# Query and key rows of a relative-position attention layer made by projections of four heads, in place of a round trip through HBM

**Trace summary.** One profiled execution on the slowest core, in us unless ns is written; L12 is line 12 of the kernel. 1 busy time (PEld: TensorE's weight loads), 2 busy tenths in 40 slices (PEclk: granted clock), 3 DMA queues, 4 the chain that ended last, 5 costly groups with the idle time before them and its releaser, 6 DMA issues.

```text
span 1037.1 us, 17944 instructions
## 1 busy us (share of the span) xinstructions
PE 842.9 (81%) x4844; PEld 540.1 (52%) x4844; DVE 724.3 (70%) x2101; ACT 654.1 (63%) x1158; POOL 132.9 (13%) x355
## 2 busy tenths in 40 slices
PE   2478877988789878988789878889789897998856
PEld 0354544554456545655456545555456554665535
DVE  5267656876677668678588767777687785777844
ACT  3357656676675657666676757766576675756543
POOL 5101000230101201211011301111012200101000
PEclk9979889999899999999999998999999998999988
DMA  6899999999899999999999999999999998999700
GB/s 128 267 333 325 336 340 346 340 333 334 296 346 315 298 344 316 351 310 327 327 320 337 322 354 302 345 317 325 338 318 340 318 351 299 338 316 349 277 1 21
DMA packets 89010, 316.32 MB, mean 305 GB/s; under 512 B 15729, under 2 KB 17393, under 8 KB 72561
## 3 DMA queue, kind: packets, MB, share of 16 engines
q1 hardware_dynamic: 85968, 314.96, 91.1%
q10 hardware_dynamic: 2976, 0.66, 0.3%
HBM read 165.88 MB, written 149.68 MB: 304 GB/s over the span
## 4 chain that ended last, share of the span: by engine, by line
PE 41%; DMA 24%; DVE 13%; issue 9%; ACT 9%; SPq 3%; DVEq 0%; ACTq 0%; POOL 0%; POOLq 0%
DMA q_rows<-q_split 15%; PE act_ps L1135 10%; PE pv_ps L1153 9%; DMA raw<-raw 7%; PE act_ps L1107 7%; PE ac_ps L1119 5%; ACT raw L604 4%; DVE score L805 3%; PE aux_ps L1038 3%; DVE score L815 2%; SPq L371 2%; PE aux_ps L1026 2%; ACT prob_t L612 2%; DVE stats L722 2%; PE aux_ps L1009 1%
## 5 line engine op out<-in xcount | busy, mean ns | idle before, releaser
L612 ACT ACTIVATE prob_t<-act_ps 128x512 f32<-128x512 f32 x512 | 288.6, 603 | 173.9 <-PE act_ps L1135 165.9
L604 ACT ACTIVATE raw<-act_ps 128x512 f32<-128x512 f32 x512 | 271.5, 609 | 161.4 <-PE act_ps L1107 157.3
L815 DVE TENSOR_SCALAR score<-score,row_max 128x512 f32<-128x512 f32 x512 | 242.9, 494 | 173.6 <-PE ac_ps L1119 133.1
L1135 PE MATMUL act_ps<-ident,score 128*128 128x128 f32 x2048 | 305.8, 284 | 57.0 <-DVE score L815 47.5
L805 DVE CUSTOM_DVE_ANT_0 score<-ac_ps,score 128x512 f32<-128x512 f32 x512 | 340.5, 684 | 11.0 <-DMA score<-raw 11.0
L1135 PEld LDWEIGHTS act_ps<-ident,score 128*128 128x128 f32 x2048 | 248.2, 146 | 168.6 <-issue 100.8
L1119 PE MATMUL ac_ps<-k_rows,q_rows 128*128 128x512 f32 x512 | 239.5, 499 | 18.7 <-DVE row_max L805 18.0
L1107 PE MATMUL act_ps<-pos_rows,q_rows 128*128 128x512 f32 x512 | 171.8, 439 | 56.5 <-DMA q_rows<-q_split 56.3
L1107 PEld LDWEIGHTS act_ps<-pos_rows,q_rows 128*128 128x128 f32 x512 | 95.5, 201 | 141.2 <-issue 85.4
L1153 PE MATMUL pv_ps<-prob_t,v_cols 128*32 128x512 f32 x1024 | 142.7, 633 | 0.8 <-ACT prob_t L612 0.8
L1119 PEld LDWEIGHTS ac_ps<-k_rows,q_rows 128*128 128x128 f32 x512 | 95.9, 198 | 50.2 <-DVE row_max L805 35.4
(11 more groups left out here) (117 smaller groups left out, 565.2 us busy)
## 6 DMA issues: line engine op xcount, KB each, us to landing
raw<-raw SPq DMA_DIRECT2D x256, 513.0 KB, 6.0
score<-raw SPq DMA_DIRECT2D x128, 1024.0 KB, 8.8
q_rows<-q_split SPq DMA_DIRECT2D x128, 128.0 KB, 7.5
q_split<-split SPq DMA_DIRECT2D x32, 256.0 KB, 5.8
k_rows<-k_split SPq DMA_DIRECT2D x256, 32.0 KB, 6.6
k_split<-split SPq DMA_DIRECT2D x16, 256.0 KB, 6.9
x_prep<-L_attn_x SPq DMA_DIRECT2D x8, 256.0 KB, 5.4
x_post<-L_attn_x SPq DMA_DIRECT2D x7, 256.0 KB, 6.6
```

What stands on the lines that cost most here:

```text
L604: nc.scalar.activation(raw[:, k % 2, it, 1:ROW], act_ps[it][:], ACT.Copy).then_inc(raw_copied, 1)
L612: nc.scalar.activation(prob_t[:, prob_slot((k - LAG_EXP) % H), jt, :], act_ps[jt][:], ACT.Exp, scale=SCALE).then_inc(exp_done, 1)
L815: nc.vector.tensor_scalar(s, s, row_max[:, c:c + 1], None, ALU.subtract).then_inc(shifted_max, 1)
L1135: last = nc.tensor.transpose(act_ps[jt][:, it * P:(it + 1) * P], score[:, slot, it, jt * P:(jt + 1) * P], ident[:])
```

**Starting point.**

| | before |
|---|---|
| median of 3 runs | 1040.81 us (1032.04 to 1041.26) |
| the profiled execution, its span | 1038.85 us, 1037.1 us |
| TensorE busy (weight loads beside it) | 842.9 us, 81% (540.1 us, 52%) |
| VectorE busy | 724.3 us, 70% |
| ScalarE busy | 654.1 us, 63% |
| GpSimd busy | 132.9 us, 13% |
| TensorE granted clock, mean | 0.952 |
| moved by DMA | 316.32 MB, mean 305 GB/s |
| first and last raw-score matmul start | 32.7 us, 967.4 us |
| chain that ended last: PE, DMA, DVE, ACT | 41%, 24%, 13%, 9% |
| of it the loads of `q_rows` | 15% |

**Task.**

```python
x = x + attn(layernorm(x))          # x: 8 x 512 x 128 f32, 16 heads of width 8
x = x + ffn(layernorm(x))

# attn
xn = (x - mu) * rsqrt(var + EPS) * gamma + beta
q, k, val = (xn @ Wq + bq), (xn @ Wk + bk), (xn @ Wv + bv)   # each reshaped (b, s, H, HD)
p = (pe @ Wpos).reshape(s, H, HD)
AC = einsum('bihd,bjhd->bhij', q + u, k)
BD = relative_shift(einsum('bihd,jhd->bhij', q + v, p))
attn = softmax((AC + BD) / sqrt(d), axis=-1)
out = einsum('bhij,bjhd->bihd', attn, val).reshape(b, s, d) @ Wf + bf

# ffn
h = gelu(einsum('btd,hd->bth', x, absmean(W_fc)))    # absmean: weights to -1, 0, 1
return einsum('bth,dh->btd', layernorm(h, ln_w, ln_b), absmean(W_proj))
```

**Patch.** The weight columns of q, k and the position projection are laid out so that one projection gives 128 rows: four copies (the products of parts) of the 8 dimensions of four heads. A group of four heads is projected at a time, so a batch has four query and four key projections, and the rows stand where the scores want them. ScalarE writes the hi part of all rows (rounded by the tile's type), and VectorE makes the lo part of the rows that want it, reading the same bank. For keys ScalarE also keeps the full values of the lo rows in `k_full`. `k_rows` now holds one tile for each head of a group, with zeros in the rows of the other three; one transfer from SBUF to SBUF of every fourth row of `k_group` fills a head's rows. The position rows are placed likewise once, by four transfers. The tensors `q_split`, `k_split` and `p_split` in HBM, `split` in SBUF and GpSimd's subtractions are gone. The uses of `aux_ps` are scheduled anew.

```diff
-BANK_USES = [(1, "start", "tern", "gamma"), (4, "start", "tern", "fc_t"), (5, "start", "tern", "proj_t"),
-             (1, "start", "vals", "v"), (3, "start", "tail", "h0"), (4, "start", "tail", "h1"),
-             (5, "start", "tail", "h2"), (6, "start", "tail", "h3"), (6, "end", "post", "sums"), (7, "start", "tail", "proj"),
-             (8, "start", "prep", "xn_t"), (9, "start", "prep", "q"), (10, "start", "post", "heads"),
-             (10, "end", "post", "attn_out"),
-             (11, "start", "prep", "k"), (12, "start", "post", "x2_t"), (13, "start", "post", "fc0"),
-             (13, "end", "post", "fc1"), (14, "end", "post", "fc2"), (15, "end", "post", "fc3")]
-PREP_USES = [name for _, _, work, name in BANK_USES if work == "prep"]
-PROLOGUE_USES = ["pos"] + PREP_USES + ["v"]
+BANK_USES = [(1, "start", "tern", "gamma"), (1, "start", "vals", "v"), (2, "start", "rows", "q1"),
+             (3, "start", "tail", "h0"), (3, "end", "tail", "h1"), (4, "start", "rows", "k1"), (4, "end", "tern", "fc_t"),
+             (4, "end", "tail", "h2"), (5, "start", "tern", "proj_t"), (5, "start", "tail", "h3"), (6, "start", "rows", "q2"),
+             (6, "end", "post", "sums"), (7, "start", "tail", "proj"), (8, "start", "rows", "k2"), (9, "start", "rows", "q3"),
+             (10, "start", "post", "heads"), (10, "end", "post", "attn_out"), (11, "start", "rows", "k3"),
+             (12, "start", "post", "x2_t"), (12, "end", "prep", "xn_t"), (13, "start", "post", "fc0"),
+             (13, "end", "post", "fc1"), (14, "start", "prep", "q0"), (14, "end", "post", "fc2"), (15, "start", "prep", "k0"),
+             (15, "end", "post", "fc3")]
+GROUP_AT = {step: name for step, _, _, name in BANK_USES if name[0] in "qk"}
+PROLOGUE_USES = ["xn_t", "q0", "k0", "v"]
 PROLOGUE = -1
 N_POST_W = 2 + 2 * FT
-N_PREP_W = 10
+N_PREP_W = 7
...
-        q_rows = sb("q_rows", [P, RING, S], F32R)
-        k_rows = sb("k_rows", [P, RING, S], F32R)
+        qv_rows = sb("qv_rows", [P, 2, S], F32R)
+        qu_rows = sb("qu_rows", [P, GROUPS, S], F32R)
+        k_group = sb("k_group", [P, 2, S], F32R)
+        k_full = sb("k_full", [P, S])
+        k_rows = sb("k_rows", [P, GROUP, S], F32R)
         pos_rows = sb("pos_rows", [P, H, S], F32R)
...
             def load_x(b):
                 if not (isinstance(b, int) and b == 0):
-                    sp.wait_ge(k_stored, b * 32)
+                    sp.wait_ge(aux_free, bank_index(b - 2, "xn_t") + 1)
                 sp.dma_start(x_prep[:], at(x, b).rearrange("(p t) d -> p t d", p=P)).then_inc(x_loaded, 16)
 
-            def store_split(b, kinds):
-
-                for kind in kinds:
-                    sp.wait_ge(split_lo, b * 3 + kind + 1)
-                    for part in range(2):
-                        row = (2 * kind + part) * HD
-                        rows = at(q_dram, b)[:, row:row + HD, :] if kind < 2 else at(k_dram, b)[:, :, part, :]
-                        sp.dma_start(rows, split[:, kind, part, :].bitcast(F32)
-                                     ).then_inc(q_stored if kind < 2 else k_stored, 16)
-
-            def load_q(b, k):
-
-                slot = k // 2 % RING
-                sp.wait_ge(q_stored, b * 64 + 64)
-                n = b * H + k
-                if not (isinstance(n, int) and n < 2 * RING):
-                    sp.wait_ge(content_done, (n - 2 * RING + 2) * T)
-                for i in range(2):
-                    sp.dma_start(q_rows[64 * i:64 * i + 64, slot, :].bitcast(F32),
-                                 at(q_dram, b)[k + i].unsqueeze(1).to_broadcast([4 * HD, 2, S])).then_inc(q_loaded[slot], 16)
-
             def load_k(b, k):
 
-                slot = k % RING
-                if k == 0:
-                    sp.wait_ge(k_stored, b * 32 + 32)
-                n = b * H + k
+                n = unit(b, k, 1)
+                if n is None:
+                    return
+                i = (k - 1) % GROUP
+                g = turn(b, k, 1, GROUP)
+                if i == 0:
+                    sp.wait_ge(k_ready, g + 1)
                 if not (isinstance(n, int) and n < RING):
                     sp.wait_ge(content_done, (n - RING + 1) * T)
-                for part in range(2):
-                    row = 64 * (k % 2) + 2 * HD * part
-                    sp.dma_start(k_rows[row:row + 2 * HD, slot, :].bitcast(F32),
-                                 at(k_dram, b)[k].rearrange("d r m -> (d r) m")).then_inc(k_loaded[slot], 16)
+                sp.dma_start(k_rows[i:P:GROUP, i, :].bitcast(F32),
+                             k_group[i:P:GROUP, (k - 1) // GROUP % 2, :].bitcast(F32)).then_inc(k_loaded[i], 16)
 
             load_x(0)
             for dst, src in ((wq_sb, wq), (wk_sb, wk), (wv_sb, wv)):
                 sp.dma_start(dst[:], src).then_inc(prep_w_loaded, 16)
             sp.dma_start(bv_all[:], bv.partition_broadcast(P)).then_inc(prep_w_loaded, 16)
 
-            sp.wait_ge(pos_lo, 1)
-            for part in range(2):
-                sp.dma_start(p_dram[:, :, part, :], split[:, 0, part, :].bitcast(F32)).then_inc(pos_stored, 16)
-            sp.wait_ge(pos_stored, 2 * 16)
+            sp.wait_ge(pos_lo, 2 * GROUPS)
             sp.wait_ge(zeroed_pool, 1)
-            for unit_row in range(2):
-                for part in range(2):
-                    row = 64 * unit_row + 2 * HD * (2 + part)
-                    sp.dma_start(pos_rows[row:row + 2 * HD, unit_row:H:2, :].bitcast(F32),
-                                 p_dram[unit_row:H:2].rearrange("h d r m -> (d r) h m")).then_inc(pos_loaded, 16)
-            store_split(0, (0, 1, 2))
+            for i in range(GROUP):
+                sp.dma_start(pos_rows[i:P:GROUP, i:H:GROUP, :].bitcast(F32), pos_group[i:P:GROUP].bitcast(F32)).then_inc(pos_loaded, 16)
...
-                    if has_units(b):
-                        if k % 2 == 0 and k + 2 < H:
-                            load_q(b, k + 2)
-                        elif k + 2 == H and has_prep(b):
-                            load_q(b + 1, 0)
-                        load_k(b, k)
+                    load_k(b, k)
...
-            def lo_parts(b, kinds=(0, 1, 2)):
-                for kind in kinds:
-                    use = (None, "q", "k")[kind]
-                    pool.wait_ge(split_full, b * 4 + kind + 2)
-                    if use:
-                        pool.wait_ge(aux_free, bank_index(b - 1, use) + 1)
-                    lo = split[:, kind, 1, :]
-                    nc.gpsimd.tensor_tensor(lo, lo.bitcast(F32), split[:, kind, 0, :].bitcast(F32),
-                                            ALU.subtract).then_inc(split_lo, 1)
...
-            act.wait_ge(aux_filled, bank_index(PROLOGUE, "pos") + 1)
-            nc.scalar.activation(pos_full, aux_ps[:], ACT.Copy).then_inc(pos_split, 1)
-            nc.scalar.activation(split[:, 0, 0, :], aux_ps[:], ACT.Copy).then_inc(aux_free, 1)
+            for g in range(GROUPS):
+                act.wait_ge(pos_done, g + 1)
+                nc.scalar.activation(pos_group[:, g, :], act_ps[g][:], ACT.Copy).then_inc(pos_hi, 1)
...
-            def prep_split(b, use, kind, bias, last=True):
-
-                act.wait_ge(aux_filled, bank_index(b - 1, use) + 1)
-                if not (isinstance(b, int) and b == 0):
-                    act.wait_ge(*((q_stored, b * 64) if use == "q" else (k_stored, b * 32)))
-                else:
-                    act.wait_ge(pos_stored, 2 * 16)
-                nc.scalar.activation(split[:, kind, 1, :].bitcast(F32), aux_ps[:], ACT.Identity, bias=bias).then_inc(split_full, 1)
-                hi = nc.scalar.activation(split[:, kind, 0, :], aux_ps[:], ACT.Identity, bias=bias)
-                hi.then_inc(aux_free if last else split_full, 1)
-
-            act.wait_ge(setup, 2)
+            def query_rows(body, b, g):
+
+                act.wait_ge(aux_filled, bank_index(body, f"q{g}") + 1)
+                nc.scalar.activation(qv_rows[:, g % 2, :], aux_ps[:], ACT.Identity, bias=bqv_g[:, g:g + 1]).then_inc(q_hi, 1)
+                nc.scalar.activation(qu_rows[:, g, :], aux_ps[:], ACT.Identity, bias=bqu_g[:, g:g + 1]).then_inc(q_hi, 1)
+
+            def key_rows(body, b, g):
+
+                act.wait_ge(aux_filled, bank_index(body, f"k{g}") + 1)
+                G = b * GROUPS + g
+                if not (fixed(G) and G < 1):
+                    act.wait_ge(k_ready, G)
+                nc.scalar.activation(k_full[:], aux_ps[:], ACT.Identity, bias=bk_lo_g[:, g:g + 1], scale=lo_strip).then_inc(k_hi, 1)
+                if not (fixed(G) and G < 2):
+                    act.wait_ge(content_done, (G - 1) * (GROUP * T))
+                nc.scalar.activation(k_group[:, g % 2, :], aux_ps[:], ACT.Identity, bias=bk_g[:, g:g + 1]).then_inc(aux_free, 1)
+
+            act.wait_ge(setup, 7)
             prep_sqrt(0)
             prep_xn_t(0)
-            prep_split(0, "q", 0, bqu_c, last=False)
-            prep_split(0, "q", 1, bqv_c)
-            prep_split(0, "k", 2, bk_c)
```

(158 more changed lines are left out.)

22 lines of the change are left out of this document (4 added, 18 removed).

**After the run.** The kernel now needs 4.6% more time.

The kernel with the change takes 1085.86 us (median of 4 runs, 1082.69 to 1087.80), the kernel before on the same chip 1038.67 us: ratio 1.0462, 95% interval 1.0403 to 1.0520. It is slower by 4.6%. The profiled execution has a span of 1080.9 us.

The account below looks back on a forecast made before the run. Transfers bound the kernel first, TensorE right behind, then TensorE. A batch falls from 117 to 114 us, 24 us over eight; with a 4 us earlier start, 1040 - 28 = 1012 us, likeliest 1008, range 968 to 1050.

Parts of the forecast that it names:

- Two limits lie close together, the transfers first.: Steady 112 us stretch: transfers hold the 16 DMA engines 98% of the time, TensorE right behind, busy 95.4 us.
- The 56 us of waits are sure to go, 7 us a batch.: TensorE's waits for query rows: all 56 us go, 7 us in each batch.
- TensorE becomes the limit; with about 4 us of handoffs a batch takes 114 us.: Whole batch: TensorE's work goes from about 100 to 110 us; with handoffs 114, 3 us less than before.
- Three more of each are 10.4 us a batch.: TensorE: three more query projections (two matmuls of 1.08 us each) and key projections (two of 0.66) add 10.4 us a batch.
- Neither reaches the limit: Added passes a batch: ten on ScalarE, 7 us, and twelve on VectorE, 8 us, leave both engines below the limit.
- Some 4 us earlier start.: Prologue: loses the first query rows' split, store and load, gains position work on VectorE, and starts some 4 us earlier.
- The other side: Added projections wait in TensorE's chain; 10.4 us a batch outweigh 7 removed: about 1067 us; slower by over 1%, chance 0.21.

**Why the prediction was wrong.**

**Main cause.** The change trades 29 MB of transfers for work in order on TensorE, VectorE and ScalarE in every batch. With only the stores and loads of the query rows (the query trip) taken out of the kernel before, its first three batches got 30.4 us shorter and the last 5.8, and the four between (476.4 and 477.8 us) did not. These four follow the engines and not those transfers: with the change they grew by 37.2 us and TensorE's busy time by 38.0, of which 36.1 are the projections, with its idle time unchanged (68.7 and 67.8 us). The kernel before with the six more projections a batch alone is 3.8% slower (3.0 to 4.5%); the change with the added projections cut to 8 columns is 2.8% slower than before, with the added hi and lo passes cut 1.75%, with both cut 1.0%. The uncut change is 4.6% slower. The passes cut are those of three groups of heads in four: nine of the twelve added a batch on VectorE, and twelve on ScalarE, where the change adds ten. The length of the added work thus costs 3.6 points, give or take 0.9. Taking the query trip out of the kernel before gives 2.3% by itself, so the change lost 6.9 points beside that gain, and 3.3 of them stay open.

**"Two limits lie close together, the transfers first."** Wrong for most of the run. The DMA engines' share of 98% was read as a limit. Without the query trip the steady batches take 119.4 us instead of 119.1, at a share of 0.88 instead of 0.98: the share did not show transfers that something waits for. What the submission queue itself waited for was a better sign: 283.5 and 95.6 us, its two longest waits in the trace of before, were for ScalarE's copies of raw scores, and 30.0 us for the landing of a raw write.

```profile
SPq L416 <- ACT raw L604: 283.5, 192, 5.0
SPq L415 <- ACT raw L604: 95.6, 38, 5.4
...
SPq L425 <- DMA raw<-raw: 30.0, 22, 3.2
```

**"The 56 us of waits are sure to go, 7 us a batch."** The waits went, the time did not. The total was spread evenly over eight batches, but 38 us of it lie in the others and only 18.6 in batches 3 to 6, 4.65 us each, and 17.3 of these at the four turns of the loop, which runs once a batch. There VectorE stands about 5 us for nothing that the profile shows, and TensorE now waits for VectorE. In the kernel before without the query trip the same happens, and TensorE's busy time for the same matmuls rose by 5.9 us besides, at a granted clock of 0.95 for 0.97. The turn in the kernel after, from its timeline (start, us, engine, line; in brackets the idle time before):

```profile
512.46 0.73 PE L1107 MATMUL act_ps<-pos_rows,qv_rows 128*128 128x512 f32 x2
...
516.46 0.69 DVE L820 COPY hid<-aux_ps 128x512 f32<-128x512 f32 x1 [5.51 <-issue]
...
518.08 1.11 PE L1137 MATMUL act_ps<-ident,score 128*128 128x128 f32 x4 [4.88 <-DVE score L805]
```

No query row is waited for, and TensorE stands 4.88 us all the same, until VectorE has come back after 5.51.

**"TensorE becomes the limit; with about 4 us of handoffs a batch takes 114 us."** This is the step that failed, and it set the sign. TensorE at 110 us of work was right (445.79 / 4 = 111.4 measured), but 4 us of idle time were assumed, without a source, for a batch that had 17 (68.7 / 4) and still has 17 (67.8 / 4). The prediction's own numbers, 117 us a batch with 100 of work and 7 of waits for query rows, left 10 us of other idle time, which gives 120 us and a slower kernel. And even the 7 did not go in the steady batches: with the query trip alone taken out of the kernel before, they kept 16 of their 17 us of idle time ((477.8 - 413.64) / 4). The forecast work plus the old idle time is 110 + 17 = 127 us, where 128.4 was measured.

**"Three more of each are 10.4 us a batch."** Nearly right: 73.0 us in all by the two lines of the projections, 9.1 a batch.

**"Neither reaches the limit", of ScalarE and VectorE.** Their added busy time was sized about right (68 us on VectorE and 45 on ScalarE, 64 and 56 forecast), and wrongly set to nothing in the sum. VectorE is 75% busy in the steady stretch, yet cutting the added hi and lo passes to 8 columns brings back 2.7%, and cutting the added projections only 1.7%. With the passes cut, TensorE's idle time in that stretch falls from 67.8 to 59.0 us. Every step passes scores from TensorE to VectorE, back for the turn, and on to ScalarE, and the added passes stand in line between these on both engines, so their work delays TensorE although each has idle time in the sum. That cutting the passes gives time back is measured; this path of the delay is a reading of the order of work. Moving the lo passes of the queries to the end of VectorE's step took its 66 us wait for ScalarE down to 13 and the ratio only from 1.0462 to 1.0417, within the noise, so it is the amount of work, not that one wait.

**"Some 4 us earlier start."** The raw scores start 2.1 us later, at 34.8 us. The first batch's statistics on VectorE begin at 17.61 us, at 11.10 before, behind eight subtractions for the position rows. The chain that ended last, in the kernel after at that point (start, us, what):

```profile
11.84 0.68 DVE prob_t L655
12.56 0.70 DVE prob_t L655
...
16.89 0.70 DVE prob_t L655
17.61 0.68 DVE stats L694 x3
```

**The other side.** The prediction also named a way to a slower kernel, added projections in TensorE's chain that outweigh the waits removed, and gave 1067 us. That mechanism is part of what happened. It was 19 us short of the measured 1085.86, since it kept 7 us a batch of gain that the steady batches do not have and counted nothing for the passes.

**What stays open.** With projections and passes cut, the change is still at 1.0102 where the removal of the query trip alone stands at 0.9768, 3.3 points or some 34 us. By the traces of these two, whose spans differ by 43 us, 14.4 us of the 43 lie in batches 0 to 2, 13.1 in batches 3 to 6, 4.1 in batch 7, 2.2 ahead of the first scores and 9.2 behind the last. Some of it is work that was not cut: over the whole run VectorE is busy 763.2 us in the change with both cut, for 724.3 in the kernel before. In the steady batches one place stands out, step 14, at whose start the first query projection of the next batch now stands, which was never cut: 8.3 to 8.6 us there in every variant of the change, 5.7 in every variant of the kernel before. Whether the rest is the new order of the bank's uses, its hand-overs or the loads of key rows in early batches was not tried apart.

**What to carry to other kernels.**

Before counting a removed wait as gain, look at it in the stretch where the time is spent, batch by batch, and ask who else stands still at the same moment: here two thirds of the waits lay outside the steady batches, and nearly all the rest under a gap of another engine. A DMA share near 100%, here 98%, was not a limit by itself; take the transfers out and see, or ask which wait for a landing ends last. Work moved from the transfers to engines that pass data round in order costs much of its length even on an engine that is busy only three quarters of the time (with 15.7 us less VectorE work in the steady stretch, and 16.7 less on ScalarE, it was 12.5 us shorter), so for the steady state predict TensorE's new busy time plus its old idle time. With the busy time that each trace shows and the 17.2 us of idle time of the kernel before, this comes within 2.5 us of the steady batch of the kernel after, of the kernel before without the query trip or with projections added, and of the change with projections, passes or both cut. It leaves out what work on VectorE and ScalarE does to the idle time: it was 2.5 us too low with the projections cut and 2.4 too high with the passes cut.

**What the runs showed of the hardware.**

At each turn of the loop VectorE stands still for some 5 us with no releaser in the profile: 20.8 us at four turns in the kernel before, 23.7 in the kernel after, 7.5 at the longest.

```profile
DVE hid L820 <- issue: 23.7, 4, 7.5
```

The Trainium skill, "Advanced Engine Details and Errata", section Control Flow Timing, puts a compare-and-branch at about 108 ns. The trace's gap of 5.51 us is some fifty times that figure, so a branch of that cost does not explain it; what does, no run here shows.

TensorE's clock fell behind such a gap. Stretches around one turn of the kernel after:

```profile
505.00:512.00 7.00, 6.81 (x39) 4.57 (x39) 5.51 (x16) 5.97 (x12) 0.00 (x0) 1.00 0.94 277
512.00:518.00 6.00, 1.20 (x10) 0.30 (x2) 1.54 (x4) 1.46 (x3) 0.00 (x0) 0.92 0.96 321
518.00:523.00 5.00, 4.92 (x20) 2.65 (x21) 3.35 (x10) 1.19 (x2) 0.00 (x0) 0.50 0.95 246
523.00:530.00 7.00, 6.07 (x40) 4.43 (x38) 2.42 (x7) 6.12 (x8) 0.00 (x0) 0.94 0.09 35
```

TensorE was busy 1.20 of 6 us from 512 to 518, and was then granted half of its clock (1.2 of 2.4 GHz) for the next 5 us, in which four transposes took 1.11 us (from 518.08) instead of 0.66 (from 528.75). The Trainium skill, "TensorE: Matmul & The Clock Gate", Part 1, calls the throttled state the default that activity releases; the trace agrees, with 0.50 granted right after the idle stretch and 0.94 from 523 to 530.
